# Row sums taken by ScalarE with the high halves, and TensorE's order within the step rearranged

## The diff under test

The sums over columns, `xsum`, are now made by ScalarE: the copy of `tr` to the high half of xT is cut into eight instructions of 128 columns, each with an accumulated sum, and VectorE's reduction is gone. The high half is announced after four pieces and after eight, and VectorE makes the low half in two instructions. TensorE does the down product in two halves with the fold transposes between them. The forward transform follows after one base chunk (before: three), and the backward transform stands after base chunk 5, ahead of chunks 6 and 7 (before: behind all eight). VectorE makes the weights wf and the fold's low half before the statistics of the channel three ahead, and then the maximum for the softmax.

```diff
@@ -672,7 +672,7 @@
         base_ready = sem("base_ready")
         names = ("stats1 rstd1 norm1 xn_ready fold_even even_folded fold_odd1 fold_odd t1_done foT_hi foT_lo f_done sq_done "
                  "p_ready t2_done pT_hi pT_lo i_done o_copied corr_done vals_ready wexp_done "
-                 "wf_ready acc0_done x2_ready stats2 rstd2 norm2 x2n_ready t3_done xT_hi xT_lo xsum_ready down_done sc_ready "
+                 "wf_ready acc0_done x2_ready stats2 rstd2 norm2 x2n_ready t3_done xT_hi xT_lo down_done sc_ready "
                  "mean_done smax_done sexp_done hs_ready h_tr hT_hi hT_lo base_done acc_done out_ready").split()
         S = {n: sem(n) for n in names}
         gathered = [sem(f"gathered{s}") for s in range(GATHERS)]
@@ -698,14 +698,14 @@
 
             return not isinstance(r, int) or 0 <= 2 * r + u + off < NT
 
-        def upto(eng, name, r, u, off, per=1):
+        def upto(eng, name, r, u, off, per=1, short=0):
 
             sm = S[name]
             if isinstance(r, int):
                 if 2 * r + u + off >= 0:
-                    eng.wait_ge(sm, per * (2 * r + u + off + 1))
+                    eng.wait_ge(sm, per * (2 * r + u + off + 1) - short)
             else:
-                eng.wait_ge(sm, r * (2 * per) + per * (u + off + 1))
+                eng.wait_ge(sm, r * (2 * per) + per * (u + off + 1) - short)
 
         def dma_upto(eng, sems, r, u, off, per=16):
 
@@ -893,8 +893,12 @@
 
                     upto(act, "base_done", r, u, -1)
                     upto(act, "t3_done", r, u, 1)
-                    A(xT[:, t, 0].rearrange("p c h -> p (c h)"), tr[:, :, :].rearrange("p a b -> p (a b)"), ACT.Copy)\
-                        .then_inc(S["xT_hi"], 1)
+                    upto(act, "sc_ready", r, u, 0)
+                    for b in range(2):
+                        for c in range(4 * b, 4 * b + 4):
+                            last = A(xT[:, t, 0, c], tr[:, b, (c % 4) * P:(c % 4 + 1) * P], ACT.Copy,
+                                     accum_out=xsum[:, c:c + 1])
+                        last.then_inc(S["xT_hi"], 1)
             steps(act, step)
 
         @block.vector
@@ -939,10 +943,7 @@
                         ALU.mult, ALU.add).then_inc(S["out_ready"], 1)
                 if has(r, u, 0):
 
-                    V.tensor_reduce(xsum[:, :], tr[:, :, :].rearrange("p a (c h) -> p (a c) h", h=P), axis=AX, op=ALU.add)\
-                        .then_inc(S["xsum_ready"], 1)
-
-                    dve.drain()
+                    upto(dve, "xT_hi", r, u, 0, 2)
                     V.tensor_tensor(xkq[:, :, :], kq[:, :, :].rearrange("p c e -> p e c"),
                                     xsum[:, :].unsqueeze(1).broadcast_to([P, E, IC]), ALU.mult)
                     dve.drain()
@@ -951,32 +952,32 @@
 
                     V.tensor_copy(nk[:, :], n1[:, (u + 1) % 2])
                     dve.drain()
+                if has(r, u, 1):
+
+                    t = (u + 1) % 2
+                    upto(dve, "wexp_done", r, u, 1)
+                    V.reciprocal(rsum[:, 0:1], wsum[:, :])
+                    dve.drain()
+                    V.tensor_tensor(rsum[:, 1:2], rsum[:, 0:1], nk[:, 0:1], ALU.mult)
+                    dve.drain()
+                    ts(wf[:, t, 0:6], e6[:, :], rsum[:, 1:2])
+                    ts(wf[:, t, 6:7], e6[:, 5:6], rsum[:, 1:2], 1.0, ALU.mult, ALU.add)
+                    V.tensor_copy(wf[:, t, 7:8], nk[:, 1:2])
+                    dve.drain().then_inc(S["wf_ready"], 1)
+                if has(r, u, 2):
+                    upto(dve, "foT_hi", r, u, 2)
+                    V.tensor_tensor(foT[:, 1].rearrange("p c h -> p (c h)"), tr[:, :, :].rearrange("p a b -> p (a b)"),
+                                    foT[:, 0].rearrange("p c h -> p (c h)"), ALU.subtract).then_inc(S["foT_lo"], 1)
                 if has(r, u, 3):
                     a = (u + 3) % 2
                     dma_upto(dve, k_loaded, r, u, 3)
                     stats(kt[:, a], st, mv, c1[:, a], "stats1")
-                if has(r, u, 1):
-
-                    t = (u + 1) % 2
-                    upto(dve, "wexp_done", r, u, 1)
-                    V.reciprocal(rsum[:, 0:1], wsum[:, :])
-                    dve.drain()
-                    V.tensor_tensor(rsum[:, 1:2], rsum[:, 0:1], nk[:, 0:1], ALU.mult)
-                    dve.drain()
-                    ts(wf[:, t, 0:6], e6[:, :], rsum[:, 1:2])
-                    ts(wf[:, t, 6:7], e6[:, 5:6], rsum[:, 1:2], 1.0, ALU.mult, ALU.add)
-                    V.tensor_copy(wf[:, t, 7:8], nk[:, 1:2])
-                    dve.drain().then_inc(S["wf_ready"], 1)
                 if has(r, u, 0):
 
                     upto(dve, "mean_done", r, u, 0)
                     V.tensor_reduce(soft[:, 0:1], mean[:, :], axis=AX, op=ALU.max)
                     dve.drain()
                     ts(soft[:, 1:2], soft[:, 0:1], -SCORE).then_inc(S["smax_done"], 1)
-                if has(r, u, 2):
-                    upto(dve, "foT_hi", r, u, 2)
-                    V.tensor_tensor(foT[:, 1].rearrange("p c h -> p (c h)"), tr[:, :, :].rearrange("p a b -> p (a b)"),
-                                    foT[:, 0].rearrange("p c h -> p (c h)"), ALU.subtract).then_inc(S["foT_lo"], 1)
                 if at(r, u, -2):
 
                     dve.wait_ge(down_hi, 1)
@@ -1045,9 +1046,13 @@
                     V.max_index(i8[:, :], m8[:, :], cb[:, 1:HALF + 1])
                 if has(r, u, 1):
                     t = (u + 1) % 2
-                    upto(dve, "xT_hi", r, u, 1)
-                    V.tensor_tensor(xT[:, t, 1].rearrange("p c h -> p (c h)"), tr[:, :, :].rearrange("p a b -> p (a b)"),
-                                    xT[:, t, 0].rearrange("p c h -> p (c h)"), ALU.subtract).then_inc(S["xT_lo"], 1)
+                    upto(dve, "xT_hi", r, u, 1, 2, 1)
+                    for b in range(2):
+                        if b == 1:
+                            upto(dve, "xT_hi", r, u, 1, 2)
+                        V.tensor_tensor(xT[:, t, 1, 4 * b:4 * b + 4].rearrange("p c h -> p (c h)"), tr[:, b],
+                                        xT[:, t, 0, 4 * b:4 * b + 4].rearrange("p c h -> p (c h)"), ALU.subtract)\
+                            .then_inc(S["xT_lo"], 1)
                 if has(r, u, 2):
                     dve.drain()
                     ts(lag[:, 0:3], i8[:, 0:3], 1.0, None, ALU.add)
@@ -1072,8 +1077,8 @@
             mm = nc.tensor.matmul
             PASSES = ((0, 0), (0, 1), (1, 0))
 
-            def down_product(x):
-                for c in range(IC):
+            def down_product(x, chunks):
+                for c in chunks:
                     for a, b in PASSES:
                         first, last = c == 0 and (a, b) == (0, 0), c == IC - 1 and a == 1
                         m = mm(hps[:, :], x[:, a, c], d16[:, b, c], start=first, stop=last)
@@ -1125,48 +1130,51 @@
                 if at(r, u, 0):
                     pe.wait_ge(down_lo, 1)
                 if has(r, u, 0):
-                    upto(pe, "xT_lo", r, u, 0)
+                    upto(pe, "xT_lo", r, u, 0, 2, 1)
 
                     upto(pe, "hs_ready", r, u, -1)
-                    down_product(x).then_inc(S["down_done"], 1)
+                    down_product(x, range(0, IC // 2))
                 if has(r, u, 2):
                     a = (u + 2) % 2
                     upto(pe, "fold_odd", r, u, 2, 2)
                     upto(pe, "even_folded", r, u, 2)
 
-                    upto(pe, "xsum_ready", r, u, 0)
+                    upto(pe, "xT_lo", r, u, 0, 2)
                     transposes(tr_flat, fo[:, a].rearrange("p a b -> p (a b)"), 8).then_inc(S["t1_done"], 1)
                 if has(r, u, 0):
+                    upto(pe, "xT_lo", r, u, 0, 2)
+                    down_product(x, range(IC // 2, IC)).then_inc(S["down_done"], 1)
                     upto(pe, "sc_ready", r, u, 0)
                     mm(mean[:, :], mean_of[:, :], sc[:, :], start=True, stop=True).then_inc(S["mean_done"], 1)
 
                     upto(pe, "out_ready", r, u, -1)
-                    base(x, range(0, 3))
+                    base(x, range(0, 1))
                 if has(r, u, 2):
                     upto(pe, "foT_lo", r, u, 2)
 
                     upto(pe, "corr_done", r, u, 1)
                     forward().then_inc(S["f_done"], 1)
+                if has(r, u, 0):
+                    base(x, range(1, 4))
+                    upto(pe, "hs_ready", r, u, 0)
+                    if has(r, u, 2):
+
+                        upto(pe, "foT_lo", r, u, 2)
+                    transposes(tr[:, 1], hs[:, :], RC).then_inc(S["h_tr"], 1)
+                if has(r, u, 2):
+                    upto(pe, "p_ready", r, u, 2)
+                    transposes(tr[:, 0], pw[:, :], 4).then_inc(S["t2_done"], 1)
                 if at(r, u, 0):
                     pe.wait_ge(w_lo, 1)
                 if has(r, u, 0):
-                    base(x, range(3, 5))
```

(28 more changed lines are left out.)

## What the kernel has to compute

```python
h = _L0_tok_ref(log_dt, Lambda, x, 1024)          # (64, 128, 1024)
h = h + _L0_attn_ref(_layernorm(h))
h = h + _L0_ffn_ref(_layernorm(h), W_org, lora_down, lora_up, lora_keys, Wq)

# attention
f = rfft(x); corr = irfft(f * conj(f))
weights, delay = top_k(corr, 6); w = softmax(weights)
out = sum over the 6 delays of w * x rolled by delay
# feed-forward
base   = einsum('bsi,oi->bso', x, W_org)
q      = einsum('bi,ki->bk', x.mean(axis=1), Wq)
coeffs = softmax(einsum('bk,ek->be', q, keys) / sqrt(128))
h      = einsum('bsi,eir->bser', x, down)
delta  = einsum('be,bser,ero->bso', coeffs, h, up)
out    = base + delta
```

## Where the time went without the edit

| what | value |
|---|---|
| median of three runs | 2172.6 us (2168.28 to 2173.11) |
| the profiled execution's time | 2169.25 us, span 2167.4 us |
| busy: PE, DVE, ACT, POOL | 1928.2, 1853.5, 796.6, 828.6 us (89, 86, 37, 38% of the span) |
| start of VectorE's low half of xT in two steps in a row | 1201.42 and 1230.43 us, 29.0 us apart |
| VectorE's work between the end of that and the start of the weighted sums | 1202.7 to 1213.73 us |
| ScalarE's copy out of PSUM, 1024 and 512 columns | 1.02 and 0.59 us |
| TensorE's idle time in one step: before the down product, before the x2n transposes | 0.33 to 0.65 us, 0.81 us |
| gathers: first issued at 1205.72 us; issue to landing, median | 7.4 us |
| granted TensorE clock, whole span | 0.978 |

### One profiled run, no edit

How to read it: one execution, slowest core, us unless ns; L and a number is a source line. 1 busy time by engine, 2 the same in 40 slices (tenths; PEclk the granted TensorE clock), 3 DMA queues, 4 the chain that set the end, 5 groups by cost and what they waited for, 6 DMA issues and landing times.

```text
span 2167.4 us, 32865 instructions
## 1 busy us (share of the span) xinstructions
PE 1928.2 (89%) x10644; PEld 1115.5 (51%) x10644; DVE 1853.5 (86%) x3587; ACT 796.6 (37%) x1435; POOL 828.6 (38%) x913
## 2 busy tenths in 40 slices
PE   0467537999999999999999999999999999999998
PEld 0455423555555555555555555555555555555553
DVE  8999758888888888888888888888888888888874
ACT  6699832332333323333233332233323333233321
POOL 3000042444444444444444444444444444444431
PEclk9999858999999999999999999999999999999999
DMA  5277764555555545555555545555555555555542
GB/s 217 86 217 230 208 237 165 185 190 188 174 194 192 173 177 177 181 194 191 187 174 194 188 168 181 180 183 194 184 185 183 194 186 170 180 180 185 184 156 78
DMA packets 120071, 394.80 MB, mean 182 GB/s; under 512 B 12272, under 2 KB 12656, under 8 KB 119920
## 3 DMA queue, kind: packets, MB, share of 16 engines
q1 hardware_dynamic: 73968, 226.73, 29.3%
q0 software_dynamic: 46080, 167.79, 24.2%
HBM read 260.25 MB, written 134.22 MB: 182 GB/s over the span
## 4 chain that ended last, share of the span: by engine, by line
PE 31%; DVE 28%; DVEq 11%; issue 6%; POOL 5%; ACT 4%; DMA 2%; POOLq 0%; ACTq 0%
DVE x L1009 11%; PE acc L1086 11%; PE hps L1079 7%; PE acc L1094 4%; PE fe L1103 4%; PE tr L1117 3%; POOL pw L808 3%; DVEq L1011 2%; DVE st L914 2%; DVE x L938 2%; DVEq L916 2%; DMA gb<-k_twice,idx 2%; DVEq L1052 2%; DVE foT L978 2%; PE fe L1111 2%
## 5 line engine op out<-in xcount | busy, mean ns | idle before, releaser
L1086 PE MATMUL acc<-w,xT 128*128 128x512 f16 x3072 | 693.8, 379 | 0.0
L1009 DVE SCALAR_TENSOR_TENSOR x<-gb,wfac,x 128x1024 f32<-128x1024 f32 x320 | 521.3, 1629 | 27.8 <-DMA gb<-k_twice,idx 14.0
L1086 PEld LDWEIGHTS acc<-w,xT 128*128 128x128 f16 x3072 | 301.0, 99 | 320.0
L790 POOL DMA_INDIRECT gb<-k_twice,idx x320 | 307.8, 962 | 154.2 <-issue 154.2
L1094 PE MATMUL acc<-u,hT 128*128 128x512 f16 x1536 | 352.2, 379 | 1.9 <-DVE u L1022 1.0
L1079 PE MATMUL hps<-d,xT 128*128 128x512 f16 x1536 | 344.7, 381 | 9.9 <-DVE xT L1049 9.9
L1079 PEld LDWEIGHTS hps<-d,xT 128*128 128x128 f16 x1536 | 145.7, 98 | 204.0 <-DVE xT L1049 33.5
L1094 PEld LDWEIGHTS acc<-u,hT 128*128 128x128 f16 x1536 | 149.9, 98 | 156.6 <-DVE hT L926 1.4
L886 ACT ACTIVATE x2n<-x,n 128x1024 f32<-128x1024 f32 x64 | 79.4, 1240 | 382.2 <-POOL n L820 382.2
L582 PE MATMUL ps_k<-wav,wp 128*128 128x256 f32 x512 | 130.6, 419 | 77.9 <-DVE wp L566 77.9
L1103 PE MATMUL fe<-fwd,foT 128*128 128x256 f16 x1536 | 181.5, 276 | 10.4 <-DVE foT L978 9.7
(11 more groups left out here) (186 smaller groups left out, 2609.0 us busy)
## 6 DMA issues: line engine op xcount, KB each, us to landing
k_twice<-kt SPq DMA_DIRECT2D x128, 512.0 KB, 3.5
k_rows<-kst SPq DMA_DIRECT2D x64, 512.0 KB, 6.4
kt<-k_rows SPq DMA_DIRECT2D x64, 512.0 KB, 3.2
kb<-k_rows SPq DMA_DIRECT2D x64, 512.0 KB, 6.4
out<-x SPq DMA_DIRECT2D x64, 512.0 KB, 3.3
gb<-k_twice,idx POOLq DMA_INDIRECT x320, 7.2
wa<-in_w_re SPq DMA_DIRECT2D x16, 256.0 KB, 2.8
wb<-in_w_im SPq DMA_DIRECT2D x16, 256.0 KB, 3.0
```

The lines of the kernel that those rows point to most:

```text
L790: G.indirect_dma_start(gb[:, s], None, twice[(u + 1) % 2], bass.IndirectOffsetOnAxis(ap=idx[:, s:s + 1], axis=0)).then_inc(gathered[s], 16)
L1009: last = stt(x2[:, t], gb[:, s], wf[:, t, s:s + 1], x2[:, t], ALU.mult, ALU.add)
L1086: m = mm(acc[:, o], x[:, a, c], w16[:, b, c, o * 512:(o + 1) * 512], start=c == 0 and (a, b) == (0, 0), stop=False, skip_group_check=True)
```

## Forecast, written ahead of the run

It took one loop through VectorE's low halves, TensorE and ScalarE to set the step; the loop grows 0.9 us in some 62 steps, 56 us, giving 2228 us, range 2155 to 2275.

## Timing with the edit

Change in run time: +4.7%.

The changed kernel takes 2274.87 us (median of four, 2266.93 to 2278.27) against 2172.12 us (median of four of the kernel before): 4.7% slower, ratio 1.0471, interval 1.0441 to 1.0501. That is 102.7 us. Of the work that changed places, VectorE lost 51.5 us and ScalarE took on 69.8 us; TensorE does the same matmuls as before.

The account below looks back on a forecast made before the run.

Parts of the forecast that it names:

- The loop: VectorE's low half of xT through the low half of pT, then TensorE, ScalarE and VectorE to the next xT, repeats.
- The step before: A steady step before the change: 29.0 us, with about 28.0 us of TensorE work and VectorE nearly as full.
- The way it saw to a gain: ScalarE's pieces overlap better, VectorE waits earlier, pT comes a microsecond sooner: 28.6 us a step, 2148 us; faster: chance 0.21.
- The growth of the step: Loop grows 0.7 to 1.2 us, taken as 0.9 us in each of some 62 steps, 56 us.
- Backward starts when pT is ready: From pT's low half (1221.75) to the end of the x2n transposes (1229.15): 1.33 + 2.59 + 2.59 + 0.89 = 7.4 us.
- ScalarE's pieces: Copy of xT's high half in eight pieces with sums: estimated 0.35 us each, 2.8 us in all against 1.02.
- VectorE's saving: Reduction of 1.21 us gone, exponential and acc0 no longer hidden: weighted sums about 0.65 us earlier, pT's low half near 1221.75.
- The gap before the down product: TensorE's gap of 0.3 to 0.65 us, closed by the halved down product, but not on the loop.

## Review

### Why the prediction was right in direction and short in size

The forecast was 2228 us, range 2155 to 2275, slower with a chance of 0.71. Measured: 2274.87 us, 0.13 us inside the range; that it lies inside at all is luck.

**Main cause.** TensorE's new order of base chunks. With that order alone put back the changed kernel took 2178.47 us instead of 2274.87, so it accounts for 96 of the 103 us. It works in two ways, and undoing the second pays only once the first is undone:

1. Two base chunks (2.59 us) stand behind the backward transform. Backward waits for the low half of pT, and everything behind it, up to the transposes of x2n, decides when the next xT is there and so when VectorE's next round starts. Before the change TensorE was the late one and started backward 1.25 us behind that half; after it, in 32 of some 53 steps, it stood waiting for it. Time from backward to the x2n transposes went from 4.40 to 6.51 us. Moving only these two chunks ahead of backward gave 2222.7 us, 52 us back.
2. TensorE comes to the transposes of pw with four chunks done instead of five, while GpSimd delivers pw about when it did: the forward transform, now ahead of two of the chunks that it stood behind, ends 3.3 us sooner in its step, but the work between it and pw stands behind other work in ScalarE's and GpSimd's lists, and pw is ready only 0.5 us sooner. TensorE stood idle there 82.4 us in 1600 us (12.0 before). With no chunk behind backward this wait stayed at 81.8 us and the kernel was still 2.4% slow. Moving one chunk ahead of the pw transposes alone gave 2267.92 us, 7 us less and hardly clear of the noise, since TensorE then waited 82.6 us for pT instead.

Part of the loss is the clock. In the changed kernel the granted clock stood at 1.2 GHz for 47.8 us of the 1600 us; work done in that time would have taken half of it at 2.4 GHz, so it accounts for at most about 24 us of that stretch. The steps agree: the 14 in which it fell took 31.51 us on average, the 39 others 29.80, 1.7 us more each and 24 us in all, of some 89 us that the 53 steps grew by (the same steps have the longest waits for pw, so the two are not wholly taken apart). In the kernel before, and with the base chunks put back, it never fell there. The Trainium skill, "TensorE: Matmul & The Clock Gate", section "What's actually happening", says that the gate lets through either half or all of the clock pulses, by how busy the engine has been; the 0.50 and 1.00 of this trace agree.

**Step by step:**

- *The loop.* The prediction said that VectorE's low halves, backward, the two chunks behind it, the x2n transposes and the copy of xT make the loop that sets the step. The chain of waits after the change runs along just that, and moving the two chunks ahead of backward gave 52 us back. Right.
- *The step before.* It took 29.0 us for the steady step. That was the longer kind of two: the steps before the change alternate between 28.08 and 29.01 us, and the mean is 28.54. The forecast step of 29.9 us was close to the 30.2 measured, but the growth was counted from the wrong base: 29.9 - 28.54 is 1.36 us a step, over 62 steps 84 us and not 56. This is the term that made most of the miss of 47 us. The way it saw to a gain, 28.6 us a step and 2148 us, fails by the same base: the kernel before already did 28.54.
- *The growth of the step.* Its own terms put the whole xT at 1232.7 to 1232.9 us against 1231.6, 1.1 to 1.3 us later; it named 0.7 to 1.2 and took 0.9, without a reason for the lower figure.
- *Backward starts when pT is ready.* It assumed no wait between the two. On average 0.69 us lie there after the change, most of it in the 14 of 53 steps in which pw came late and the clock fell (2.15 us there, 0.17 us in the others). The steps without a fall took 29.80 us, close to the 29.9 forecast. The wait for pw and the clock that falls with it, half of the mechanism, had no place in the sum. Missed.
- *ScalarE's pieces.* Estimated at 0.35 us each, 2.8 us together. Measured: a new piece every 0.25 us, the whole from 1222.73 to 1224.90, 2.17 us. The step from the first piece to the low half of xT grew by 0.44 us, where the estimate had made it more than a microsecond. Right mechanism, too large.
- *VectorE's saving.* Forecast: the weighted sums, and with them the low half of pT, 0.65 us sooner, out of 1.21. Measured from idx (the addition that readies the addresses of the gathers) to the first weighted sum: 0.46 (8.97 to 8.51); from there to the end of pT's low half it took 0.20 us longer (8.58 to 8.78), so pT gained 0.26 us. VectorE waits 0.42 us a step for the exponential, which the new order no longer hides; that part was forecast. Putting VectorE's order back alone gave 2261.65 us, 13 us less.
- *The gap before the down product* closed. Forecast was 0.3 to 0.65 us, off the loop; those are the idle times of the weight loads there, while the matmuls themselves waited 0.2 us at most, 4.6 us in 1600. What the halved down product is worth by itself was not run.

The copy of xT, about 0.8 us a step too dear, made up for most of the missing wait (0.69) and of the saving that was 0.39 us too large; the wrong base, 0.46 us a step, stood uncorrected. The sums on ScalarE, taken by themselves, are a gain: 0.35% with the old order (2163.56 against 2171.19 us). It is small because 0.73 us of the 1.21 us saved per step turned into waiting for the gathers, and because what reached pT was lost to TensorE, which was not yet free for backward, and to the longer copy of xT (each 0.4 to 0.5 us).

### What to carry to other kernels

Work that fills a wait must not stand behind an instruction that starts late and ahead of one on which the next round depends: find the loop that carries the step, and put filler ahead of its late arrivals, not between them and the loop's next link. When steps alternate, take the mean over many before adding to one. Starting a piece of work sooner brings its result sooner only if the engines behind it are free: here the forward transform ended 3.3 us sooner and pw 0.5 us. A saving on a full engine is worth only the distance to the next arrival; of the 1.2 us saved here, 0.7 went into waiting for the gathers.

### What the runs showed of the hardware

- A copy of 128 columns out of PSUM with an accumulated sum, and its read-out, follow each other every 0.25 us on ScalarE, the same as the pair with 8 columns (0.25 us from the exponential's start to the next instruction; that one takes its bias from a tile, so the two differ in more than the columns). Eight such pairs of 128 took 2.17 us against 1.02 us for one copy of 1024 columns.
- GpSimd's addition for pw and VectorE's weighted sum lengthen each other, and by their records it is the one that starts second that takes longer. In the kernel before, a pw addition that started at 1216.97 us, as one weighted sum was ending and ahead of the next at 1217.29, took 1.37 us, and that next sum 2.13 us instead of 1.28; one that started at 1245.83, behind a sum at 1245.56, took 2.14 us, and that sum 1.28. After the change nearly all pw additions start into a running sum and take about 2.24 us, mean 2.26 over the run against 1.77. The Trainium skill, "SBUF — State Buffer", section "SBUF: two separate sides", says that of a VectorE instruction with both inputs in SBUF and a GpSimd instruction that reads SBUF, the one that starts first holds a shared pair of ports for its whole length while the other is blocked. The growth of whichever starts second, by 0.8 to 0.9 us, fits that, though no run took them apart.
- Waiting alone did not bring the clock down. With both new orders and no sums TensorE waited 169.5 us in 1600 us, more than in any other kernel, and the granted clock stayed at the upper level; in the changed kernel, with 110.2 us of waits, it fell 14 times, each time in or right behind a wait for pw, one of 2.83 us among them. What of the waits' length or place decides was not tested.
